# A graph network on one core: the edge sort bunched, the count and message phases moved, and a tail two node tiles ahead by half products

**Profile.** One profiled execution on the slowest core, in us unless ns is written; L12 is line 12 of the kernel. 1 busy time (PEld: TensorE's weight loads), 2 busy tenths in 40 slices (PEclk: granted clock), 3 DMA queues, 4 the chain that ended last, 5 costly groups with the idle time before them and its releaser, 6 DMA issues.

```text
span 1796.0 us, 22772 instructions
## 1 busy us (share of the span) xinstructions
PE 1669.5 (93%) x7621; PEld 1352.8 (75%) x7621; DVE 1052.9 (59%) x1937; ACT 565.9 (32%) x923; POOL 888.6 (49%) x879
## 2 busy tenths in 40 slices
PE   7999999905999999999999999999999879999997
PEld 6888888704777777888888888878878667777786
DVE  4446300005665766477777762878688885555486
ACT  3221111201333333354544542545455431111000
POOL 0008777776777772366656531767577421121000
PEclk9999999957999999999999999999999889999999
DMA  6313333220122122567666634676666642443643
GB/s 222 112 48 95 96 96 96 50 54 27 39 86 83 45 86 89 205 204 226 179 216 206 185 109 169 199 231 201 194 210 201 224 153 91 153 152 111 260 154 106
DMA packets 115115, 254.30 MB, mean 142 GB/s; under 512 B 25061, under 2 KB 25436, under 8 KB 114870
## 3 DMA queue, kind: packets, MB, share of 16 engines
q0 software_dynamic: 39904, 89.23, 18.1%
q1 hardware_dynamic: 41142, 92.41, 15.1%
q10 hardware_dynamic: 33952, 71.20, 10.6%
HBM read 185.13 MB, written 77.80 MB: 146 GB/s over the span
## 4 chain that ended last, share of the span: by engine, by line
PE 67%; DVE 7%; issue 2%; POOL 1%; another core or an unknown queue 0%; ACT 0%; DMA 0%; DVEq 0%; ACTq 0%; POOLq 0%
PE PG L694 42%; PE PM L718 9%; PE PG L783 6%; PE PG L852 5%; PE PM L705 3%; PE PG L802 2%; DVE X L1336 1%; DVE STATS L1330 1%; DVE XLO L1071 1%; DVE X L1353 1%; DVE GATE L1352 1%; PE PM L791 1%; PE PM L772 0%; DVE TANH L1342 0%
## 5 line engine op out<-in xcount | busy, mean ns | idle before, releaser
L694 PE MATMUL PG<-WHI,XHI 128*128 128x512 f32 x1600 | 637.4, 398 | 70.1 <-DVE WLO L1071 70.1
L694 PE MATMUL PG<-WHI,XLO 128*128 128x512 f32 x1600 | 627.1, 392 | 0.0
L694 PE MATMUL PG<-WLO,XHI 128*128 128x512 f32 x1600 | 626.9, 392 | 0.0
L694 PEld LDWEIGHTS PG<-WHI,XHI 128*128 128x128 f32 x1600 | 302.5, 189 | 134.9 <-DVE WLO L1071 68.6
L694 PEld LDWEIGHTS PG<-WHI,XLO 128*128 128x128 f32 x1600 | 302.1, 189 | 63.9
L694 PEld LDWEIGHTS PG<-WLO,XHI 128*128 128x128 f32 x1600 | 302.2, 189 | 60.8
L1071 DVE TENSOR_TENSOR WLO<-WRAW,WHI 128x512 fp32r<-128x512 f32 x176 | 124.5, 718 | 225.9 <-ACT WHI L875 214.7
L611 POOL DMA_INDIRECT WORK<-y,IDX x176 | 191.8, 1090 | 121.2 <-DVE SPLO L1226 55.4
L882 ACT ACTIVATE STAGE<-PG 128x512 f32<-128x512 f32 x200 | 118.9, 594 | 410.0 <-PE PG L694 401.6
L611 POOL DMA_INDIRECT RAW<-y,IDX x176 | 192.7, 1095 | 86.5 <-DVE SPLO L1226 44.2
L536 POOL DMA_INDIRECT records<-RREC,IDX x160 | 204.6, 1279 | 61.0 <-issue 43.7
(11 more groups left out here) (168 smaller groups left out, 1897.6 us busy)
## 6 DMA issues: line engine op xcount, KB each, us to landing
y<-STAGE ACTq DMA_DIRECT2D x200, 256.0 KB
WRAW<-in_L_gnn_weight_dram SPq DMA_DIRECT2D x30, 1024.0 KB
WRAW<-in_L_gnn_w_gate_dram SPq DMA_DIRECT2D x8, 1024.0 KB
WORK<-y SPq DMA_DIRECT2D x10, 512.0 KB, 6.3
GATE<-y SPq DMA_DIRECT2D x10, 512.0 KB
x<-X ACTq DMA_DIRECT2D x10, 512.0 KB, 6.0
WORK<-x SPq DMA_DIRECT2D x10, 512.0 KB, 4.7
WORK<-in_x_dram SPq DMA_DIRECT2D x9, 512.0 KB, 3.7
```

The lines of the kernel that those rows point to most:

```text
L694: last = pe.matmul(PG[:, bank, :], lhs[:, k, t * P:(t + 1) * P], rhs[:, j % 2, k, :], start=(k == 0 and n == 0), stop=(k == KT - 1 and n = ...
```

**Starting point.**

| | before |
|---|---|
| median of 3 runs | 1794.18 us (1793.83 to 1794.49) |
| the profiled execution's own time | 1797.81 us |
| its span | 1796.0 us |
| TensorE busy | 1669.5 us (93%), 7621 matmuls |
| VectorE busy | 1052.9 us (59%) |
| ScalarE busy | 565.9 us (32%) |
| GpSimd busy | 888.6 us (49%) |
| mean granted TensorE clock | 0.971 |
| GpSimd, 160 scatters of the sorted records | 204.6 us busy, 61.0 us idle ahead of them, from 130.6 us on |

**Task.**

```python
# layer 0
u = x @ root + bias
for r in range(8):
    mask = (edge_type == r).astype(x.dtype)
    sums = segment_sum(x[src] * mask[:, None], dst, num_segments=n)
    cnt = segment_sum(mask, dst, num_segments=n)
    u = u + (sums / jnp.maximum(cnt, 1.0)[:, None]) @ weight[r]
z = jnp.concatenate([u, x], axis=1) @ w_gate + b_gate
x1 = _layernorm(x + jnp.tanh(u) * z + x * (1.0 - z))
# layer 1, with self loops
deg = segment_sum(jnp.ones_like(dst), dst, num_segments=n)
norm = rsqrt(deg)[src] * rsqrt(deg)[dst]
out = segment_sum((x1 @ W)[src] * norm[:, None], dst, num_segments=n) + b
return _layernorm(x1 + relu(out))
```

**Change tried.** Sort: the eight scans of the edge sort run in the first seven output tiles and not one per tile, and the offsets are taken at tile 7, not 14. Schedule: the count setup moves from half step 112 to 128, the count phase from 120-208 to 133-213, the first message run from 220-308 to 226-311, and the second ends at 396, not 400. The root bias is put into the running sums by a load and a broadcast copy instead of zeroing them and adding the bias later. The gathers take their row numbers from the records directly. Tail: u of tile 0 is turned two half steps ahead of the last unit's end; the gate products are made by column halves in the order below, with a second home for u, tanh, x1 and the gate's PSUM banks for tile 1; GpSimd loads the second layer's weights and makes their low parts; VectorE adds the gate's bias; the counts of the first convolution have a home of their own, and the last convolution and its norm are made by column halves.

```diff
-COUNT_AT = (3, 0)
-RUN0_AT = (5, 20)
-RUN1_BODY = 8
-SETUP_AT = (2, 32)
-LATE = 5
+OFFSETS_JT = NT - 3
+SETUP_STEP = 128
+COUNT_FROM, COUNT_TO = 133, 213
+RUN0_FROM, RUN0_TO = 226, 311
+RUN1_FROM, RUN1_TO = 325, 396
+TURN_STEP = 398
+STEPS_ALL = SUBSTEPS * (UNITS_Y + 4) // 2
+def spread(start, end):
+    steps = end - start
+    bounds = [k * NPAIR // steps for k in range(steps + 1)]
+    return {start + k: range(bounds[k], bounds[k + 1]) for k in range(steps)}
...
# sync
-            load_unit(UNITS_Y + 5, 1, w_gate[0:D], 1)
             load_u(1)
             sp.wait_ge(gemm_done, (UNITS_Y + 4) * NT)
+            for k in range(KT):
+                sp.dma_start(wraw[:, 1, k, :], w_gate[k * P:(k + 1) * P, HW:D]).then_inc(w0_in[k], 16)
...
# gpsimd
+            def bias_into_sums(run):
+                pool.dma_start(U[:, 0, :], b_root[run * HW:(run + 1) * HW].partition_broadcast(P)).then_inc(bias_in, 16)
-                    nc.gpsimd.tensor_copy(IDX[:, b, :], REC[:, bass.ds(i * (2 * RING) + b * RING, RING), 0]).then_inc(idx_set, 1)
...
+                for tile in range(ETILES):
+                    after(pool, msg_split, tile + run * ETILES - (ROWS - 1))
+                    pool.indirect_dma_start(
+                        out=raw[tile % ROWS], out_offset=None, in_=y_d[0:(run + 1) * YROWS, :],
+                        in_offset=bass.IndirectOffsetOnAxis(ap=REC[:, tile, 0:1], axis=0),
...
+            pool.wait_ge(gemm_done, (UNITS_Y + 4) * NT)
+            pool.wait_ge(w0_in[KT - 1], 32)
+            for h in range(2):
+                for c in range(2):
+                    rows = w_gcn[c * (D // 2):(c + 1) * (D // 2), h * HW:(h + 1) * HW]
+                    pool.dma_start(gcn_raw[...], rows...).then_inc(gcn_in[2 * h + c], 16)
+            def gcn_low(h, k):
+                pool.wait_ge(gcn_high_done, h * KT + k + 1)
+                nc.gpsimd.tensor_tensor(gcn_lo[:, k, cols], gcn_raw[:, k, cols], gcn_hi[:, k, cols].bitcast(F32),
+                                        ALU.subtract).then_inc(gcn_split, 1)
-                nc.gpsimd.tensor_tensor(ROOT, ROOT, BIAS_ROOT, ALU.add).then_inc(root_ready, 1)
-                nc.gpsimd.tensor_tensor(GATE, GATE, BIAS_GATE[:, :], ALU.add).then_inc(gate_ready, 1)
...
# tensor
             turn_u(0)
-            gate(0)
+            steps(TURN_STEP, STEPS_ALL)
             turn_u(1)
-            gate(1)
-            turn_x1(0)
+            gate(0, 0)
+            gate(1, 0)
+            gate(0, 1)
             turn_u(2)
-            conv_in(0)
-            turn_x1(1)
-            for i in range(1, NT - 2):
-                gate(i + 1)
-                turn_u(i + 2)
+            gate(1, 1)
+            gate(2, 0)
+            for i in range(NT - 3):
+                turn_x1(i)
+                gate(i + 2, 1)
+                turn_u(i + 3)
                 conv_in(i)
-                turn_x1(i + 1)
-            gate(NT - 1)
+                gate(i + 3, 0)
+            turn_x1(NT - 3)
+            gate(NT - 1, 1)
+            turn_x1(NT - 2)
+            conv_in(NT - 3)
+            turn_x1(NT - 1)
             conv_in(NT - 2)
-            turn_x1(NT - 1)
             conv_in(NT - 1)
...
+            conv_by_halves(NT - 1, 1)
...
# vector
-            def sort_step(n):
+            def sort_step(jt):
...
+                elif jt == 1:
                     membership()
-                elif n - 2 < SCANS:
-                    scan_step(n - 2)
+                    scan_step(0)
+                elif jt == 2:
+                    scan_step(1)
+                    scan_step(2)
...
+                elif jt == 6:
+                    scan_step(SCANS - 1)
...
-            V.memset(WORK[:, 0:NT * HW], 0.0).then_inc(work_clear, 1)
+            def start_sums(run):
+                dve.wait_ge(bias_in, run * 16 + 16)
+                V.tensor_copy(U[:, 1:NT, :], U[:, 0:1, :].to_broadcast([P, NT - 1, HW])).then_inc(work_clear, 1)
...
+            def finish_halves(d, b):
+                for h in range(2):
+                    half = y[:, h * HW:(h + 1) * HW]
+                    dve.wait_ge(conv_done, d + h + 1)
...
+                    last = V.bn_stats(STATS[:, h, :], half)
+                norm_from_stats(y, out_ready, d + NT)
```

More of the change, by code:

```diff
@@ L57 @@
 AHEAD = 2
-COUNT_AT = (3, 0)
-RUN0_AT = (5, 20)
-RUN1_BODY = 8
-SETUP_AT = (2, 32)
-LATE = 5
[L67 to L119, removed]
+SETUP_STEP = 128
[8 more added lines that the diff above has]
+    return {start + k: range(bounds[k], bounds[k + 1]) for k in range(steps)}
+COUNT_PAIRS = spread(COUNT_FROM, COUNT_TO)
+RUN0_PAIRS = spread(RUN0_FROM, RUN0_TO)
+RUN1_PAIRS = spread(RUN1_FROM, RUN1_TO)
 class Chain:
@@ L332, in gnn_resnorm_kernel @@
         z_in = sem("z_in")
-        root_ready = sem("root_ready")
-        gate_ready = sem("gate_ready")
+        gcn_in = [sem(f"gcn_in{c}") for c in range(4)]
+        gcn_high_done = sem("gcn_high_done")
+        gcn_split = sem("gcn_split")
+        mixed = sem("mixed")
         u_ready = sem("u_ready")
@@ L345, in gnn_resnorm_kernel @@
         x1_split = sem("x1_split")
-        x1_out = sem("x1_out")
+        x1_out = [sem(f"x1_out{b}") for b in range(2)]
         var_ready = sem("var_ready")
@@ L431, in load_z @@
             def load_z(t):
-                after(sp, x1_ready, t)
+                after(sp, mixed, t)
                 sp.dma_start(GATE.rearrange("p (h n) -> p h n", h=2), gate_d[bass.ds(t * P, P), :, :]).then_inc(z_in, 16)
[L434 to L437, removed]
+                rows = min(P, N - t * P)
+                sp.dma_start(XROWS[0:rows, :], x[t * P:t * P + rows, :]).then_inc(z_in, 16)
             for b in range(2):
@@ L454, in _ @@
             load_z(0)
[L455 to L463, removed]
+            load_u(3)
+            load_z(1)
+            load_u(4)
+            load_z(2)
+            for t in range(3, NT):
+                load_z(t)
+                if t + 2 < NT:
+                    load_u(t + 2)
             sp.wait_ge(z_done, NT)
@@ L482, in _ @@
                 load_c(b, b)
-            sp.wait_ge(x1_out, 16 * NT)
+            for b in range(2):
+                sp.wait_ge(x1_out[b], 16 * NT // 2)
             sp.wait_ge(h_done, NT)
@@ L599, in _ @@
                 pool.wait_ge(work_clear, run + 1)
[L601 to L604, removed]
-                    nc.gpsimd.tensor_copy(IDX[:, b, :], REC[:, bass.ds(i * (2 * RING) + b * RING, RING), 0]).then_inc(idx_set, 1)
[L606 to L625, removed]
+                for tile in range(ETILES):
+                    after(pool, msg_split, tile + run * ETILES - (ROWS - 1))
+                    pool.sem_inc(passed_pool, 1)
+                    pool.indirect_dma_start(
+                        out=raw[tile % ROWS], out_offset=None, in_=y_d[0:(run + 1) * YROWS, :],
+                        in_offset=bass.IndirectOffsetOnAxis(ap=REC[:, tile, 0:1], axis=0),
+                        bounds_check=(run + 1) * YROWS - 1, oob_is_err=False).then_inc(got[tile % ROWS], 16)
                 if run == 0:
@@ L643, in rstd @@
                 nc.gpsimd.tensor_tensor(RSTD[:, :], VAR[:, :], MINUS_HALF[:, 0:1], ALU.pow).then_inc(rstd_ready, 1)
[L645 to L648, removed]
+            for k in range(KT // 2):
+                gcn_low(0, k)
             rstd(0)
[L650 to L658, removed]
+            for k in range(KT // 2, KT):
+                gcn_low(0, k)
+            for k in range(KT):
+                gcn_low(1, k)
+            for t in range(1, 2 * NT):
                 rstd(t)
@@ L720, in message_pair, with steps @@
                 last.then_inc(pair_done, 1)
[L722 to L728, removed]
+            def steps(start, end, pairs={}, pair_step=None):
+                for s in range(start, end):
+                    gemm(s // SUBSTEPS, s % SUBSTEPS // 2, s % 2)
+                    for pair in pairs.get(s, ()):
+                        pair_step(pair, pair)
             pe.sem_inc(cells_done, AHEAD)
@@ L773, in turn_u, with gate @@
                 last.then_inc(u_turned, 1)
-            def gate(t):
+            def gate(t, h):
+                bank = z_bank(t) + h
                 pe.wait_ge(u_split, t + 1)
[L777 to L780, removed]
-                            pe.wait_ge(w_split, (UNITS_Y + 5) * KT + k + 1)
-                        for n, (lhs, rhs) in enumerate(((ut_hi, whi), (ut_hi, wlo), (ut_lo, whi))):
-                            last = pe.matmul(PG[:, h, :], lhs[:, k * P:(k + 1) * P], rhs[:, h, k, :],
-                                             start=(k == 0 and n == 0), stop=(k == KT - 1 and n == 2))
-                last.then_inc(z_done, 1)
+                if t < 2:
+                    pe.wait_ge(evac_done, (UNITS_Y + 3) * NT + 6 + bank + 1)
+                after(pe, z_read, t if t > 2 else t - 1)
+                high, low = u_parts(t)
+                for k in range(KT):
+                    if t == 0:
```

(184 more changed lines are left out.)

233 lines of the change are left out of this document (122 added, 111 removed).

**Effect.** New time over old: 0.9466, so faster.

| | before | after |
|---|---|---|
| median | 1794.12 us (1793.83 to 1794.49, 4 runs) | 1698.41 us (1697.45 to 1699.31, 4 runs) |
| ratio, 95% interval | | 0.9466 (0.945 to 0.9483) |
| span of the profiled execution | 1796.0 us | 1695.7 us |
| TensorE busy, matmuls | 1669.5 us, 7621 | 1656.8 us, 7621 |
| granted TensorE clock | 0.971 | 0.992 |

A forecast was written before the change was run, and what follows sets the result against it. TensorE, busy for 93% of the span, was taken to bound the kernel, so only its standstills could be won. The terms summed as 1794.2 - 68 - 32 - 4 + 8 = 1698 us; predicted 1696 us, range 1682 to 1713 us.

The forecast's parts named there:

- The main term: TensorE's 65.8 us wait for low halves of weights, behind the sort: it vanishes, with about 2 us at half clock, minus 68 us.
- The slow clock behind a wait: TensorE at the half clock behind its 65.8 us wait: about 2 us, included in the minus 68 us.
- The unit boundary behind the counts: Counts end 7 half steps ahead of it; store, bias load and broadcast copy need some 22 us against 19 us: plus 4 us.
- The bunched sort: The sort's bunched scans may hold TensorE early: plus 4 us.
- The tail: Two tiles ahead and the last gate weights' conversion behind three half products keep 7 of 39 us lost: minus 32 us.
- The forecast's 39 us of loss before: In the tail: 2 us idle seven times, 14 us, plus about 25 us in 87 us from last pair to second turned tile.
- The last term: The last convolutions' start and their end by halves: 4 us less together.
- The rival: Gathers take 2.1 rather than 1.1 us, GpSimd paces both message phases, about 110 us more: 1808 us; slower overall given 0.01.

**Why the prediction was right, and where its terms were off.**

The forecast was 1696 us (1682 to 1713) from a sum of 1698 us, and the kernel took 1698.41 us. The main term was right in mechanism and size. That the sum came out within 1 us is luck: two other terms missed by some 11 us each, in opposite directions, and smaller misses also cancelled. In what follows, a half step is 12 matmuls, 2.7 us; a unit is 20 half steps on one weight; a message run is the stretch in which GpSimd gathers the product rows of 88 pairs of edge tiles for TensorE; to turn a tile is to transpose it on TensorE; u is the first layer's sum before its gate and x1 its normalised output; the count setup is VectorE's first work that needs the sorted records, and the count pairs are TensorE's.

**The main cause.** Before, TensorE stood for 65.8 us because VectorE, which makes the low halves of the weights, was itself waiting 78.0 us for the records of the sorted edges, which GpSimd's 160 scatters produce. The change hands the scatters their addresses 44 us earlier (first scatter at 86.9 instead of 130.6 us) and asks for their result 16 half steps later. With both moves undone and everything else left as changed, the kernel took 1766.46 us, 68 us more, and the wait was back at 65.4 us. The forecast's term was 68 us, and what it gave as the reason is what the traces show.

**Both moves were needed.** With only the sort put back the kernel took 1729.57 us (one run) and TensorE waited 28.7 us at the first count pair; with only the count setup put back 16 half steps it took 1726.61 us (one run) and TensorE waited 26.8 us for weights. The forecast's account (addresses 42 us earlier and the need 43 us later, 85 us against 66 us of wait) left 19 us of slack; it counted up to the next unit's weights. The count pairs need the same records earlier, so the real slack was smaller: VectorE had the records at about 371 us and some 13 us of setup to do, and TensorE was at the first count pair at 395 us, about 11 us later.

**The slow clock behind a wait.** Two microseconds were put down for it. In the kernel before, the granted clock was 0.50, the lower level of 1.2 GHz, in the windows from 380 to 424 us in which TensorE did almost nothing, and the first half step behind the wait took 4.73 us against 2.76 us; it was 1.00 again from 428 us. The Trainium skill (TensorE: Matmul & The Clock Gate, Part 1: The HAM clock gate) has the same two levels for an idle and a busy array, and the trace agrees.

**The unit boundary behind the counts.** Plus 4 us were forecast, and it cost 7.7 us: 5.2 us of wait and 2.5 us of slow clock. The mechanism was right: from the last count pair VectorE needs 24.8 us until the next weights are split (the store of the counts 10.0 us, memsets 4.3 us, the broadcast copy 4.9 us, low halves 1.9 us and some 3.6 us ahead of the store), and TensorE has work for 19.6 us. The forecast had 22 us against 19 us, so both the need was put some 3 us too low and the clock behind the wait left out.

**The bunched sort.** Plus 4 us were feared, and nothing came: TensorE's waits in the first 140 us are 8.9 us after and 9.4 us before.

**The second message run: a term that was missing.** It took 10.8 us less (11.7 us without the first turn of u, which now falls into it), and the forecast had nothing for it. Before, TensorE stood 8.0 us in that run for messages, 2.3 us of it behind a wait of VectorE on a queue that the profile does not name. With the copies of the row numbers put back alone, which GpSimd makes ahead of every eight gathers, the kernel took 1705.5 us, 7.1 us more, with one stand of 4.27 us in that run and 2.5 us of slow work behind it. GpSimd needs two gathers of 1.1 us with 0.3 us behind each for a pair that TensorE wants every 3.1 us, so it has some 0.3 us to spare, and a gather waits up to 0.9 us for a copy. The forecast looked at the direct reading of the row numbers only as a danger (gathers of 2.1 us). They take 1112 and 1092 ns, against 1090 and 1095 ns before. It missed that removing the copies gives slack where TensorE was already waiting. That the copies are the whole reason is not shown: in the kernel with sort and setup put back, which has no copies, one execution has a stand of 2.60 us at the same place of the schedule, the profiled execution before was itself some 4 us longer than the median, and the pairs are also spread a little differently than before.

**The tail.** Minus 32 us were forecast and about 21 us came: 23.3 us, less the turn of 0.9 us that moved ahead of the tail and the gap of 1.0 us counted with the last term. No run puts the tail back alone; what follows is read from the two traces. Of the 277.7 us before, 235.6 us are work (20 products of 10.9 us and 20 turns of 0.88 us), so 42 us were lost; of the 254.4 us after, 19.7 us are.

The head ends where the steady part begins, at the third turned x1 tile before and at the second after.

| loss in the tail, us | before | after |
|---|---|---|
| head | 25.8 | 8.0 |
| steady part | 10 | 0 |
| end, to the first convolution | 6.0 | 11.6 |

The forecast's 39 us of loss before were close, but its reading of them was not. The stretch of 87 us with 25 us of loss ends at the third turned x1 tile, not the second (whose turn begins 57 us behind the last pair). Two of the seven waits that it counted as 14 us lie inside that stretch, so the steady part lost 10 us, and the 6.0 us at the end were left out. What failed is the step that only 7 us would be left. After, the last unit's end to the second x1 tile's turn takes 60.6 us for 52.6 us of work (7 half products of 5.45 us, one whole of 10.9 us, four turns of 0.88 us), so 8.0 us are lost. The steady part is bare work, 23.55 us per tile instead of 25.6 us. From the eighth x1 tile's turn to the first convolution 52.4 us hold 40.8 us of work, so 11.6 us are lost: the end, which the forecast did not count, became 5.6 us worse.

- At the end, VectorE waits for the first counts (a load of 5.54 us, issued behind the stores and loads of h, the second layer's products) and only then makes the ninth tile's low half, which holds the PSUM banks of the tenth product: TensorE waits 6.8 us, and the product takes 13.50 us instead of 10.9 us. With the low half made first, this stretch was 6.2 us shorter and the kernel took 1695.35 us, 3.1 us less; the two kernels' ratios (0.945 and 0.9466) have overlapping intervals, so only the trace shows the gain plainly.
- At the head, GpSimd makes the second layer weights' low halves at 1.7 us each and VectorE's operations on SBUF take up to twice as long meanwhile. Giving them to VectorE cured the slowing but took 1701.62 us, 3.2 us more (0.9486 against 0.9466, intervals overlapping), so GpSimd's slowness is not what could simply be taken out of the head; what would shorten it stays open.

**The last term.** Four microseconds were forecast for the convolutions' start and the halved end. The gap of 1.0 us ahead of the convolutions went, and the stage behind it is 1.8 us shorter: 2.8 us. No run tells the two apart.

In sum, by the spans of the two profiled executions, of which some 4.6 us are scatter: the sort's wait with its slow clock -67.8, the boundary +7.7, small differences ahead of the second message run -4.3, the second message run -10.8, the tail with the gap -23.3, the end -1.8, together -100.3 us.

The rival, that gathers which read their row numbers straight out of the records would slow to 2.1 us and give 1808 us, did not come about, as their 1.1 us show.

**What to carry to other kernels.**

When an engine with a static order does two jobs, its wait for the slow one is paid by whoever needs the other. Work out when the slow result arrives and when each consumer first needs it, the nearest consumer included, and place the wait between the two; here both an earlier start and a later wait were needed. When a change takes small instructions from an engine whose pace is close to what TensorE asks, look for stands that this may remove, even if that engine is not on the critical path on average. In a tail that is reordered, count the loss at its head, in its steady part and at its end apart, before and after: here the steady part lost all of its 10 us of idling, the head went from 26 to 8 us, and the end, which the forecast left out, from 6 to 12 us. And compare the profiled executions with their medians before a few us in a table of stages are given a cause.

**What the runs showed of the hardware.**

- VectorE's operations with both inputs in SBUF took 2321 ns instead of 1226, and 1783 instead of 683, while GpSimd ran subtractions between SBUF tiles; the normalising tensor_scalar, with one SBUF tensor, took 1777 instead of 811 ns. An operation with one input in PSUM (692 against 684 ns) and the batch statistics with one SBUF input (686 against 684 ns) were untouched. The Trainium skill (SBUF — State Buffer, SBUF: two separate sides) says that the two engines take a shared pair of ports as an exclusive lock, VectorE when it has two SBUF inputs or runs in a 2-port mode. The rows agree for the operations with two SBUF inputs, for those with one input in PSUM and for the statistics; the lock itself, and the mode in which the tensor_scalar ran, they do not show.
- The same subtraction of 128x512 took GpSimd 1737 ns on average (1270 to 2287 ns) while VectorE worked beside it, and VectorE 680 ns while GpSimd was all but idle.
- A stand of TensorE can cost more than itself: 2.0 us behind one of 65.8 us, 2.5 us behind one of 5.2 us and another 2.5 us behind one of 4.27 us, all for work of the same kind at the half clock. Behind shorter stands it came out both ways. In the kernel before, a pair and a half step behind one of 2.03 us took 1.37 and 4.12 us instead of 0.91 and 2.72 us (granted clock 0.50 from 1190 to 1192 us). After, a product took 12.76 us instead of 10.9 us behind one of 2.9 us; behind another of 2.9 us, in the kernel with the ninth tile's low half made first, it took 11.14 us at a clock of 1.00.
- Reading a gather's row numbers (one word of each partition) straight out of the 16-byte records, and not from a packed copy, costs nothing that shows: 1112 and 1092 ns against 1090 and 1095 ns.
